# Third layer: the token permutation is inverted once, and both expert linear stages gather their slots by token number

### What does this kernel compute?

```python
h = jax.nn.relu(xf @ router_w1.T + router_b1)
router_logits = h @ router_w2.T + router_b2
router_probs = jax.nn.softmax(router_logits, axis=-1)
route_prob_max = jnp.max(router_probs, axis=-1)
routes = jnp.argmax(router_probs, axis=-1)             # one of 8 experts per token
qkv = _moe_linear(xf, routes, qkv_w, qkv_b)            # the expert's 768 x 256 matrix
...                                                    # 8 x 8 windows, 8 heads, rope
attn = jax.nn.softmax(q * SCALE @ k.swapaxes(-2, -1), axis=-1)
out = (attn @ v).swapaxes(1, 2).reshape(B_, N, C)
...
of = _moe_linear(out.reshape(-1, C), routes, proj_w, proj_b)   # the expert's 256 x 256 matrix
of = of * route_prob_max[:, None]
```

### Which lines change?

The routing additionally works out the inverse permutation: `token[p, j]`, the number of the token that belongs in row p of slot j. VectorE splits `pos` into a slot number and a row number, writes one-hot tiles of both (the row one of 128 x 4096 in four parts), and TensorE multiplies them in 32 matmuls whose sums give the token numbers; rows without a token get 0. The tokens are stored in plain order by SyncE's DMAs, and the scatter by `pos` is gone. Both linear stages fetch their slots with gathers that GpSimd issues, by `token`; their stores stay. The window stage keeps its gathers by `pos`, and stores its results in plain order from SyncE. The zeroing of the two tables in the second layer is gone.

```diff
-        zeros = sb("zeros1", [P, 2048], F32)
...
-            sp.wait_ge(zeros_set, 1)
-            per = zeros.shape[1]
-            count = 0
-            for rows in (Xs, Os):
-                flat = rows.rearrange("(p r) c -> p (r c)", p=P)
-                for o in range(0, flat.shape[1], per):
-                    sp.dma_start(flat[:, o:o + per], zeros[:, :]).then_inc(rows_zero, 16)
-                    count += 16
-            sp.wait_ge(rows_zero, count)
...
-            nc.gpsimd.memset(zeros[:, :], 0.0).then_inc(zeros_set, 1)
...
-def layer2_route(nc, sem, X, rw1, rb1, rw2, rb2, consts2, ident, group_avg, eps_col, stats, pos, pmax, expert, Xs, load_weights):
+def layer2_route(nc, sem, X, rw1, rb1, rw2, rb2, consts2, ident, group_avg, eps_col, stats, pos, pmax, expert, token, Xt, load_weights):
...
+        count = sb("count2", [P, P + 1], F32)
+        posi = sb("posi", [P, 2, PAIRS], I32)
+        place = sb("place", [P, 2, PAIRS], F32)
+        inrow = sb("inrow", [P, PAIRS, P], F16)
+        inslot = sb("inslot", [P, PAIRS, SLOTS], F16)
+        ids = sb("ids", [P, PAIRS, 2, SLOTS], F16)
+        idf = sb("idf", [P, 2, SLOTS], F32)
...
-        @block.gpsimd
-        def _(pool):
-            pool.wait_ge(xt_ready, PAIRS // 2)
-            pool.wait_ge(pos_ready, 1)
-            for i in range(PAIRS):
-                nc.gpsimd.indirect_dma_start(out=Xs, out_offset=bass.IndirectOffsetOnAxis(ap=pos[:, i:i + 1], axis=0),
-                                             in_=XT[:, i, :], in_offset=None).then_inc(scattered, 16)
-            pool.wait_ge(scattered, 16 * PAIRS)
+            for r in range(PAIRS // 2):
+                sp.wait_ge(xt_ready, r + 1)
+                sp.dma_start(Xt[2 * r * P:2 * (r + 1) * P, :].rearrange("(j p) c -> p j c", p=P), XT[:, 2 * r:2 * r + 2, :]).then_inc(x_stored, 16)
+            sp.wait_ge(x_stored, 16 * PAIRS // 2)
...
+            pe.wait_ge(ids_ready, 2)
+            for i in range(PAIRS):
+                if i % (PAIRS // ROW_PARTS) == 0:
+                    pe.wait_ge(rows_ready, i // (PAIRS // ROW_PARTS) + 1)
+                last = nc.tensor.matmul(ps[:, 0:2 * SLOTS], inrow[:, i, :], ids[:, i, :, :].rearrange("p k j -> p (k j)"),
+                                        start=(i == 0), stop=(i == PAIRS - 1))
+            last.then_inc(found, 1)
...
-            V.tensor_copy(pos[:, :], tk[3][:, :]).then_inc(pos_ready, 1)
+            step(V.tensor_copy(pos[:, :], tk[3][:, :]))
+            step(V.tensor_copy(posi[:, 0, :], tk[3][:, :]))
+            step(V.tensor_scalar(out=posi[:, 1, :], in0=posi[:, 0, :], scalar1=P.bit_length() - 1, scalar2=None, op0=ALU.arith_shift_right))
+            step(V.tensor_copy(place[:, 1, :], posi[:, 1, :]))
+            step(V.scalar_tensor_tensor(out=place[:, 0, :], in0=place[:, 1, :], scalar=-float(P), in1=tk[3][:, :], op0=ALU.mult, op1=ALU.add))
+
+            step(V.tensor_tensor(inslot[:, :, :], count[:, 0:SLOTS].unsqueeze(1).to_broadcast([P, PAIRS, SLOTS]),
+                                 place[:, 1, :].unsqueeze(2).to_broadcast([P, PAIRS, SLOTS]), ALU.is_equal))
+            V.tensor_tensor(ids[:, :, 0, :], inslot[:, :, :], count[:, 0:PAIRS].unsqueeze(2).to_broadcast([P, PAIRS, SLOTS]),
+                            ALU.mult).then_inc(ids_ready, 1)
+            V.tensor_scalar(out=ids[:, :, 1, :], in0=inslot[:, :, :], scalar1=count[:, P:P + 1], scalar2=None, op0=ALU.mult).then_inc(ids_ready, 1)
+            for k in range(ROW_PARTS):
+                n = PAIRS // ROW_PARTS
+                part = slice(k * n, (k + 1) * n)
+                V.tensor_tensor(inrow[:, part, :], count[:, 0:P].unsqueeze(1).to_broadcast([P, n, P]),
+                                place[:, 0, part].unsqueeze(2).to_broadcast([P, n, P]), ALU.is_equal).then_inc(rows_ready, 1)
 
             step(V.tensor_tensor(tcmp[:, :, :], tilec[:, :, :], ex[1][:, :].unsqueeze(1).to_broadcast([P, SLOTS, EXPERTS]), ALU.is_ge))
             step(V.tensor_reduce(out=tsum[:, :], in_=tcmp[:, :, :], axis=AX_X, op=ALU.add))
             step(V.tensor_copy(expert[:, :], tsum[:, :]))
+            dve.wait_ge(found, 1)
+            step(V.tensor_copy(idf[:, 0, :], ps[:, 0:SLOTS]))
+            step(V.scalar_tensor_tensor(out=idf[:, 1, :], in0=idf[:, 0, :], scalar=float(P), in1=ps[:, SLOTS:2 * SLOTS], op0=ALU.mult, op1=ALU.add))
+            step(V.tensor_copy(token[:, :], idf[:, 1, :]))
...
-def layer2_sorted_linear(nc, sem, tag, src, dst, weights, expert, ident):
+def layer2_sorted_linear(nc, sem, tag, src, dst, weights, expert, ident, token=None):
...
-            for b in range(XB):
-                load(b, b * P)
+            if token is None:
+                for b in range(XB):
+                    load(b, b * P)
             with sp.Fori(0, ROUNDS - 1) as r:
                 for b in range(XB):
-                    sp.wait_ge(t_done, r * XB + (b + 1))
-                    load(b, r * (XB * P) + (XB + b) * P)
+                    if token is None:
+                        sp.wait_ge(t_done, r * XB + (b + 1))
+                        load(b, r * (XB * P) + (XB + b) * P)
                     store(b, r * XB + b)
             for b in range(XB):
                 store(b, SLOTS - XB + b)
             for b in range(XB):
                 sp.wait_ge(stored[b], 16 * ROUNDS)
+
+        @block.gpsimd
+        def _(pool):
+            for j in range(SLOTS if token is not None else 0):
+                if j >= XB:
+                    pool.wait_ge(t_done, j - XB + 1)
+                nc.gpsimd.indirect_dma_start(out=xs[:, j % XB, :], out_offset=None, in_=src,
+                                             in_offset=bass.IndirectOffsetOnAxis(ap=token[:, j:j + 1], axis=0)).then_inc(x_in[j % XB], 16)
...
+            for i in range(PAIRS):
+                sp.wait_ge(o_ready, i + 1)
+                sp.dma_start(Os[i * P:(i + 1) * P, :], ob[:, i % RING, :, :, :].rearrange("p g h d -> p (g h d)")).then_inc(out_done[i % RING], 16)
+            for b in range(RING):
+                sp.wait_ge(out_done[b], 16 * len(range(b, PAIRS, RING)))
...
-            def scatter(i):
-                pool.wait_ge(o_ready, i + 1)
-                nc.gpsimd.indirect_dma_start(out=Os, out_offset=bass.IndirectOffsetOnAxis(ap=pos[:, i:i + 1], axis=0),
-                                             in_=ob[:, i % RING, :, :, :].rearrange("p g h d -> p (g h d)"), in_offset=None).then_inc(out_done[i % RING], 16)
-
             for i in range(RING - 1):
                 gather(i)
-            for i in range(PAIRS + LAG + LATE):
-                if RING - 1 <= i + RING - 1 < PAIRS:
-                    gather(i + RING - 1)
-                if 0 <= i - LAG - LATE < PAIRS:
-                    scatter(i - LAG - LATE)
-            for b in range(RING):
-                pool.wait_ge(out_done[b], 16 * len(range(b, PAIRS, RING)))
+            for i in range(RING - 1, PAIRS):
+                gather(i)
 
         @block.vector
         def _(dve):
...
-        Xs = nc.dram_tensor("tokens_by_expert", [SLOTS * P, C], F32).ap()
+        Xt = nc.dram_tensor("tokens", [N, C], F32).ap()
         QKVs = nc.dram_tensor("qkv_by_expert", [SLOTS * P, 3 * C], F32).ap()
-        Os = nc.dram_tensor("attended_by_expert", [SLOTS * P, C], F32).ap()
+        Os = nc.dram_tensor("attended", [N, C], F32).ap()
...
+                layer2_route(nc, sem, X, a["rw1"], a["rb1"], a["rw2"], a["rb2"], a, ident, group_avg, eps[:, 0:1], stats,
+                             pos, pmax, expert, token, Xt, weights[-1])
+                layer2_sorted_linear(nc, sem, "qkv", Xt, QKVs, weights, expert, ident, token)
+            with nc.cleanup_on_exit(), ExitStack() as stage:
+                weights = expert_weights(nc, stage, sem, "proj", a["proj_w"], a["proj_b"])
+                layer2_windows(nc, sem, pos, QKVs, Os, a["rope"], ident, weights[-1])
+                layer2_sorted_linear(nc, sem, "proj", Os, Ps, weights, expert, ident, token)
...
+    arrays["count"] = np.concatenate([np.broadcast_to(np.arange(P, dtype=np.float32), (P, P)), np.arange(P, dtype=np.float32)[:, None]], axis=1)
```

More of the change, by code:

```diff
@@ L1364, in _, with layer1_codebook @@
             dve.wait_ge(stats_done, TILES * CC)
-def layer1_codebook(nc, sem, X, Xs, Os, codes, codes_t, ident, group_avg, eps_col, stats):
+def layer1_codebook(nc, sem, X, codes, codes_t, ident, group_avg, eps_col, stats):
     K = codes.shape[1]
@@ L1396, in layer1_codebook @@
         ps = px[:, 0, :]
-        zeros_set = sem("l1_zeros_set")
-        rows_zero = sem("l1_rows_zero")
         e_in = sem("l1_codes_in")
@@ L1683, in layer2_route @@
         count_done = sem("l2_count")
-        pos_ready = sem("l2_pos")
+        rows_ready = sem("l2_rows")
+        ids_ready = sem("l2_ids")
+        found = sem("l2_found")
         chain_sem = sem("l2_chain")
-        scattered = sem("l2_scattered")
+        x_stored = sem("l2_x_stored")
```

(18 more changed lines are left out.)

### Where does the old version spend its time?

How to read it: one execution, slowest core, us unless ns; L and a number is a source line. 1 busy time by engine, 2 the same in 40 slices (tenths; PEclk the granted TensorE clock), 3 DMA queues, 4 the chain that set the end, 5 groups by cost and what they waited for, 6 DMA issues and landing times. The chain is left out here.

```text
span 2562.4 us, 54816 instructions
## 1 busy us (share of the span) xinstructions
PE 2293.1 (89%) x20686; PEld 1041.1 (41%) x20687; DVE 1983.1 (77%) x2280; ACT 1396.9 (55%) x1853; POOL 319.7 (12%) x289
## 2 busy tenths in 40 slices
PE   4979999997999999999999999979773979876999
PEld 1434444443443333333333333335352658642333
DVE  5989799696999999999999999969821348537223
ACT  6242332310899999999999999713220128525011
POOL 4000000000000000000000000015403016227000
PEclk9989999999999999999999999989876989886999
DMA  5010021100700000000000000151133554341001
GB/s 213 1 27 25 17 51 40 52 1 7 147 10 11 15 8 17 8 13 10 11 10 11 10 11 10 41 213 31 44 152 123 189 195 144 118 140 44 1 1 66
DMA packets 89532, 143.24 MB, mean 56 GB/s; under 512 B 32706, under 2 KB 66370, under 8 KB 86210
## 3 DMA queue, kind: packets, MB, share of 16 engines
q1 hardware_dynamic: 80578, 110.39, 13.5%
q0 software_dynamic: 8704, 29.37, 3.7%
HBM read 87.30 MB, written 52.43 MB: 55 GB/s over the span
## 5 line engine op out<-in xcount | busy, mean ns | idle before, releaser
L1201 ACT ACTIVATE prob<-S 128x1024 f32<-128x1024 f32 x1024 | 950.9, 1070 | 63.7 <-PE S L1236 53.4
L1340 DVE TENSOR_TENSOR acc<-acc,prob 128x1024 f32<-128x1024 f32 x800 | 927.8, 1229 | 2.0 <-ACT prob L1201 2.0
L1236 PE MATMUL S<-Qst,Kst 128*32 128x512 f16 x8216 | 542.0, 381 | 24.1 <-ACT prob L1201 13.5
L1262 PE MATMUL PO<-prob,V 128*32 128x512 f32 x4096 | 532.5, 595 | 8.1 <-DVE X L1309 8.0
L1236 PEld LDWEIGHTS S<-Qst,Kst 128*32 128x32 f16 x8216 | 215.7, 97 | 473.0 <-issue 225.9
L435 PE MATMUL PT<-xflat,wreg 128*128 128x512 f16 x1440 | 316.9, 381 | 0.0
L847 DVE SCALAR_TENSOR_TENSOR X<-qpad,wd,X 128x1024 f32<-128x1024 f32 (+2 forms) x192 | 231.8, 1277 | 9.5 <-ACT X L542 9.0
L389 PE MATMUL PT<-xflat,wreg 128*128 128x512 f16 x960 | 219.9, 389 | 15.3 <-DVE wreg L788 8.2
L435 PEld LDWEIGHTS PT<-xflat,wreg 128*128 128x128 f16 x1440 | 140.3, 97 | 179.4 <-issue 8.0
L1262 PEld LDWEIGHTS PO<-prob,V 128*32 128x32 f32 x4096 | 126.2, 110 | 112.8 <-DVE X L1309 12.0
L1177 POOL TENSOR_TENSOR X<-X,rsum 128x512 f32 (+1 forms) x16 | 32.5, 2032 | 991.5 <-DVE rsum L1324 991.5
(11 more groups left out here) (270 smaller groups left out, 2398.8 us busy)
## 6 DMA issues: line engine op xcount, KB each, us to landing
qkv_by_expert<-qkvy SPq DMA_DIRECT2D x40, 384.0 KB, 2.6
Qst<-q_parts SPq DMA_DIRECT2D x68, 128.0 KB, 2.9
Kst<-k_parts SPq DMA_DIRECT2D x32, 256.0 KB, 13.9
wreg<-L_conv_W_dram SPq DMA_DIRECT2D x2, 3200.0 KB, 26.3
qkvw<-qkv_w_dram SPq DMA_DIRECT2D x2, 3072.0 KB, 14.4
tokens_by_expert<-zeros SPq DMA_DIRECT2D x5, 1024.0 KB
attended_by_expert<-zeros SPq DMA_DIRECT2D x5, 1024.0 KB
qkvxs<-tokens_by_expert SPq DMA_DIRECT2D x40, 128.0 KB, 2.3
```

What stands on the lines that cost most here:

```text
L1201: nc.scalar.activation(prob[:, k % PRING, :, :], S[:, k % RING, :, :], ACT.Exp, scale=SPLIT2).then_inc(exp_done, 1)
L1236: last = nc.tensor.matmul(S[r:r + HD, k % RING, hh, :], Kst[:, g * HG + h, m * P + r:m * P + r + HD], Qst[:, g, h, :], start=True, stop=True)
L1262: last = nc.tensor.matmul(PO[h * HD:(h + 1) * HD, :], V[:, m, (g * HG + h) * HD:(g * HG + h + 1) * HD], prob[:, u % PRING, h % 2, :], star ...
L1340: nc.vector.tensor_tensor(dst, a, prob[:, (g * UN + u) % PRING, :, :], ALU.add).then_inc(dve_add, 1)
```

### What were the times without the change?

| what | value |
|---|---|
| time, median of 3 runs | 2561.35 us (2561.14 to 2571.73) |
| profiled execution, its own time | 2564.2 us |
| span of its trace | 2562.4 us |
| TensorE busy in the span | 2293.1 us (89%) |
| VectorE busy in the span | 1983.1 us (77%) |
| ScalarE busy in the span | 1396.9 us (55%) |
| GpSimd busy in the span | 319.7 us (12%) |
| first scatter of the routing starts | 1914.38 us after the start |
| first matmul of the qkv stage starts | 1961.18 us |
| first matmul of the proj stage starts | 2223.96 us |

### What happened to the run time?

The kernel now needs 1.3% less time.

| what | before | after |
|---|---|---|
| time, median | 2566.54 us (4 runs, 2561.14 to 2572.35) | 2535.13 us (4 runs, 2528.27 to 2538.99) |
| ratio after to before, 95% interval | | 0.9874 (0.9836 to 0.9913) |
| span of the profiled execution | 2562.4 us | 2530.0 us |

The change takes 31.4 us off by the medians, and 1.3% by the ratio. The median of before is here over one run more than in the table ahead of the prediction. In a later comparison, over 11 and 6 runs, the same two kernels stood at 2565.3 and 2538.3 us, ratio 0.9886 (0.9865 to 0.9906).

What follows compares the result with a forecast made beforehand. The prediction took TensorE to carry the stretch, idle while GpSimd issued 32 scatters. It summed 28 us from the shorter wait plus 5 from the zeroing minus 2 in proj to 31 us less: 2530 us, range 2518 to 2543.

Steps and rivals of the forecast that it cites:

- The main cause: Between routing and qkv stage: TensorE waits 53.90 us because GpSimd issues 32 scatters in series; the change takes 46.8 us off the path.
- The new path: After the routing: a longer VectorE chain lets TensorE start 18 to 19 us after 1914 instead of 47, saving about 28 us.
- Three one-hot operations on 1280 elements: In the VectorE chain after the routing: about 4.8 us, at 1.25 ns an element.
- The four of 1024 elements: In the VectorE chain after the routing: four operations on 1024 elements take about 5.1 us.
- the small operations with the last matmuls: In the chain after the routing: some ten small operations, with the last matmuls, take about 3 us.
- The block's end: Between routing and qkv stage: 2.2 us to end the block, read from 1956.90 to 1959.15.
- The first gather, issue and landing: At the start of the qkv stage: about 4 us, estimated from one scatter's 1.01 us and a plain load's 2.0 us.
- the 5 us credited to the missing zeroing: In the codebook layer: without zeroing, most of the 8.5 us of waiting for gathers goes, counted as 5 us saved.
- the qkv stage hide its gathers: In the qkv stage: gathers at about 1.3 us a slot hide behind TensorE.
- Proj was forecast to lose 1 to 3 us: In the proj stage: 40 gathers at 1.34 us are 54 us, against 45.9 plus 15.9 us of overlapping matmuls.
- The wait before proj starts: At the start of the proj stage: the wait of 8.0 us stays about unchanged.
- the window stage got shorter: In the window stage: the forecast was that it stays bound by TensorE, with GpSimd relieved; no saving was counted.

### Why was the prediction right, with two terms off that cancelled?

**The main cause was named rightly: TensorE stood still while GpSimd issued 32 scatters in series between the routing and the qkv stage.** From VectorE's first operation on the logits to the first transpose of the qkv stage it was 60.22 us before and 27.24 after, 33.0 less, and in four more kernels with the inverse permutation and gathers in the qkv stage it was 27.17, 27.22, 27.25, and 32.24 with extra VectorE work put in. With only half of the scatters in the kernel before it was 38.86 us: 21.4 us less for sixteen, each 1.27 us of GpSimd's time. The DMA engines were busy only 27% of the time while the 32 scatters ran, so it is their issue that took the time and not their transfers. With the inverse permutation and the qkv gathers alone, the rest of the change left out, the kernel took 2541.3 us beside 2569.03; with only the window and proj part of it, 2571.3 us.

**The new path was mis-sized: about 19 us forecast from the end of `pos`, 14.7 measured (1912.17 to 1926.85).** The forecast saved 28 us there, and 33.0 came. 4.4 us of the difference are in the new path; 0.9 us come from the other side, as the forecast took off the 46.8 us from the first scatter on, where the old path from the end of `pos` was 47.7 (1913.51 to 1961.18). The parts of the new path:

- Three one-hot operations on 1280 elements were put at 4.8 us and took 3.4. Two took 1.49 us each, close to the 1.6 worked out from an operation of 768 elements that reads PSUM; the third multiplies a 16-bit tile by one scalar per partition and took 0.55. The Trainium skill ("VectorE: DVE Perf Modes", section "Mode 4×_2P — both tricks at once") says that an operation with one 16-bit tensor source in SBUF can deliver four elements a cycle, and one with two tensors can't. The rows agree in the direction: 0.55 us against 1.49 us for the same 1280 elements, where the two slower operations read two tensors, one of them f32; that is 2.7 times less, not four.
- The four of 1024 elements took 4.62 us where 5.1 were forecast, and the small operations with the last matmuls about 2.7 where it said 3.
- The block's end took 1.1 us, from `token` ready at 1922.92 to the first gather at 1924.06, where 2.2 were forecast from the block that ended with scatters still to land. Here the last plain store of the tokens was issued 26 us earlier.
- The first gather, issue and landing, took 2.8 us (1924.06 to 1926.85), not 4. The plain load of before took 2.0 in the same place, so the gather costs 0.8 us more.

With VectorE's four operations for the row one-hots done twice, 4.9 us of added work, the stretch grew by 5.0 us, so what is added to this chain counts in full.

**The step that failed is the 5 us credited to the missing zeroing.** It was read from a wait of 8.5 us for gathered codes in the codebook layer, on the assumption that ten 1 MB writes delayed those gathers. After the change, with no such write, the wait is 8.6 us. The waits are three, of 1.9, 3.6 and 3.1 us, and they end at 1840, 1844 and 1848 us in the trace of before:

```profile
1693.57 4.24 SPq L1429 DMA_DIRECT2D tokens_by_expert<-zeros  x5
...
1840.07 0.44 PE L1547 MATMUL T<-consts,quant 128*128 128x128 f32 x2 [1.85 <-DMA quant<-codes_t_dram,idx]
1844.13 0.69 PE L1547 MATMUL T<-consts,quant 128*128 128x128 f32 x2 [3.63 <-DMA quant<-codes_t_dram,idx]
1847.88 0.69 PE L1547 MATMUL T<-consts,quant 128*128 128x128 f32 x2 [3.06 <-DMA quant<-codes_t_dram,idx]
```

That is at the very end of the layer, where TensorE has no products left to put between one gather and the next. The zeroing was issued from 1693.57 to about 1704, and its 10.5 MB had been written by about 1721, more than 110 us before the first of these waits. Their place in the timeline would have shown that the zeroing can't be behind them; the sum of a group of waits does not tell where they stand. So the term of 5 us measured nothing: the wait belongs to the layer's end, whatever was written before. What the zeroing did cost was something else and nearly nothing: GpSimd's memset of the zero tile (1.80 us) ran beside a VectorE copy of two columns, which then took 1.29 us instead of 0.17. The group statistics came 1.1 us sooner without it, and that was lost again at once, since the codebook's own load was not there yet. From the first matmul of the first layer's output projection to the routing it was 198.8 us before and 199.0 after, and between 198.7 and 202.7 in the six other traces, with the zeroing whole, halved or gone.

**The two linear stages were judged rightly, but for the start of proj.** The forecast let the qkv stage hide its gathers. It does, at 2.80 us a slot before and after, and pays 1.5 us (1.2 to 1.9 in the kernels with gathers there) before its first result, where the slots now arrive 1.25 us apart. Proj was forecast to lose 1 to 3 us and lost 2.0 (1.4 to 2.0; in two other kernels without gathers there it was 0.3 and 0.6 us longer than before, so a part of it is spread between executions). It loses them in its first ten slots and then keeps the pace of before, 1.4 us a slot: 40 gathers take 1.25 us each, 50 us in all, just under TensorE's pace. The wait before proj starts was forecast to stay at 8.0 us and was 6.4. That is most of the 1.9 us by which the window stage got shorter, though it was forecast to stay as it was: from the start of the last normalisation to proj's first transpose it is 6.0 us now and was 7.6, as a scatter had to be issued by GpSimd and land before. GpSimd, relieved of its scatters, brought nothing in the middle: TensorE was busy for 119.9 us of the stage before and 119.6 after, and the time that it stood still differs by the same 1.6 us.

**The sum.** Forecast were 28 + 5 - 2 = 31 us and 2530 us. By the traces it is 33.0 + 1.9 - 1.5 - 2.0 = 31.4 us for the stretches that the change acts in: the 5 us too little in the new path and the 5 us too much for the zeroing cancelled by luck. That the difference of the medians, 2566.54 to 2535.13, is also 31.4 is chance to that precision: the two traces differ by 32.4 us, and the later comparison by 27.0. The forecast time lies 5 us under the median mainly because it started from 2561.35, and the kernel before stands at 2565 to 2569 us over more runs.

**What stays open.** In the later comparison the gain was 27.0 us (2565.3 to 2538.3), with the same 27.2 us between logits and qkv stage. The stretch of the routing's matmuls, the same 224 records in every trace, took 43.7 and 50.0 us in two traces of kernels without the inversion, which comes only after it, and 46.9, 47.3, 53.0, 53.5, 53.5 and 53.6 in six with it, at a granted clock of 0.93 down to 0.75. With the plain stores of the tokens held back until the last logits were out it stayed at 53.5 us, and the kernel took 2537.4 us instead of 2538.3. So the stores aren't the cause; whether the changed kernels meet the lower clock more often for another reason, or by chance, eight traces can't tell. By the means, 46.8 us in the two and 51.3 in the six, it would be worth some 4 us of the gain.

### What carries over to other kernels?

Where a permutation is applied by scatters, ask whether its first consumer must wait for all of them: inverted, the same rows come as gathers that the consumer waits for one at a time, and the serial issue on GpSimd (1.25 us a transfer here) goes behind the consumer's work as long as that takes longer per tile (2.80 us in the qkv stage, 1.4 in proj). Computing the inverse on chip with one-hot tiles and accumulating matmuls cost about 11 us for 4096 tokens, against 42.5 us of scatters. Before a wait is put down to some traffic, look up in the timeline whether the two meet at all.

### What did the runs show of the hardware?

GpSimd's issue of an indirect DMA is slowed by VectorE. With the one-hot work put beside the scatters, a scatter took 0.97 us alone, and 2.30, 1.19, 1.29, 1.97 and 1.23 us while VectorE ran that work, nearly all of it operations with two tensor inputs. In the window stage of the kernel after, most gathers took 1.42 us, beside products of two tensors in SBUF, and those at the start, with VectorE idle, 0.95. In the qkv stage, where VectorE's addition reads one of its inputs from PSUM, they stayed at about 0.95. The Trainium skill ("GPSIMD Engine Reference", section "8. Key points") says that GpSimd shares its SBUF interfaces with VectorE, with contention when a VectorE instruction has two SBUF inputs or runs in a two-port mode; these rows agree, though one gather of the window stage took 0.94 us with such operations beside it, so that an overlap alone does not set the price. It matters to whoever computes something on VectorE "for free" beside a series of scatters: here the free work cost 3.1 us.

The granted clock of TensorE differs between executions of the same instructions: in the stretch of the routing's matmuls, where small matmuls of 8 columns alternate with large ones, it was 0.93 in the trace of the kernel before, 0.81 in that of the kernel with half of its scatters left out, which is identical up to there, and the stretch took 43.7 and 50.0 us (the third number from the end is the clock, as a share of 2.4 GHz; 0.50 is the other level, 1.2 GHz):

```profile
1857.28:1900.96 43.68, 43.64 (x224) 33.38 (x224) 5.93 (x14) 14.68 (x25) 0.00 (x0) 0.93 0.49 209
```

```profile
1853.88:1903.86 49.98, 49.94 (x224) 37.46 (x224) 6.01 (x15) 15.02 (x25) 0.00 (x0) 0.81 0.43 182
```

TensorE had a matmul under way nearly all the time in both. One stretch can so move a total by 6 us, and a cause of 2 to 5 us is read from the stretch that it acts in, not from the total.
